# Nine unread filler matmuls fewer in the first chunks of a four-stage transformer kernel

## The diff under test

Nine of the 43 `warm` steps are taken out of TensorE's string, with their entries in the table of banks. The steps taken out are all in the first 100 us; the other steps keep their order and their banks, and the strings of the other engines stay as they were. Written with only the first stretch of the string (the rest of the diff is the same text wrapped again):

```diff
 SEQUENCE = {
     "pe": (
-        "aaaabaacdeaaffaafbbaaffgfffffhfhffffhfaaaabbaabaaaaabahbgbcbbbbidbfffffbfffffffbjhfffhfrhhcridaaaaasajas"
-        "aaaaarrgaasabaaaffaafbbbfafffffhaffffhaffafsghhtcdsfffsfffufifyzsffaaasaaahhfffaafffthjAAAAAhAraAArAAAAa"
+        "aaaabaacdeaaffaafbbaaffgfffffhfhffffhfaaaabbaabaaaaabahbgbcbbidffffffffffffjhfffhfrhhcridaaaaasajasaaaaa"
+        "rrgaasaaaaffaaffafffffhaffffhaffafsghhtcdsfffsfffufifyzsffaaasaaahhfffaafffthjAAAAAhAraAArAAAAasAAAAsBcu"
...
-            "warm": [(k,) for k in range(43)],
+            "warm": [(k,) for k in range(34)],
```

## The program it belongs to

```python
x = hidden_states                                   # (16, 256, 128) f32
x = layernorm(x + causal_attention_16_heads(x))     # A0: low-rank q and k, heads of 8
x = layernorm(x + ffn_F0(x))                        # F0: silu(x w1) * (x w2), two gelu layers of 512, w3
x = layernorm(x + attention_16_heads(x))            # A1: full attention, heads of 8
x = layernorm(x + ffn_F1(x))                        # F1: top-1 of 8 experts, each a LoRA on a shared relu layer
```

## The kernel as it stood

| | |
|---|---|
| three runs | 890.70, 891.95, 893.51 us |
| profiled execution | 890.70 us, span 889.0 us |
| TensorE matmuls busy | 861.8 us, 97% |
| VectorE busy | 700.8 us, 79% |
| ScalarE busy | 460.9 us, 52% |
| GpSimd busy | 196.4 us, 22% |
| chain that ended last | PE 69%, DVE 15%, DMA 6%, ACT 3% |
| of it `warm` (L988) | 1% |

### Profiler output for the unedited kernel

One profiled execution on the slowest core, in us unless ns is written; L12 is line 12 of the kernel. 1 busy time (PEld: TensorE's weight loads), 2 busy tenths in 40 slices (PEclk: granted clock), 3 DMA queues, 4 the chain that ended last, 5 costly groups with the idle time before them and its releaser, 6 DMA issues.

```text
span 889.0 us, 19428 instructions
## 1 busy us (share of the span) xinstructions
PE 861.8 (97%) x7168; PEld 682.1 (77%) x7168; DVE 700.8 (79%) x2490; ACT 460.9 (52%) x861; POOL 196.4 (22%) x395
## 2 busy tenths in 40 slices
PE   8999999999999999999999999999999999999997
PEld 6877788877657876788677887788766887778866
DVE  5678769778998689983998779995899859755874
ACT  2333462657556255567556546644556664571382
POOL 6331221004310141022400133021420314010211
PEclk9999999999999999999999999999999999999999
DMA  7324040412321034202232034201332022002200
GB/s 256 112 75 134 6 134 22 128 31 74 90 86 56 19 91 138 81 14 77 72 91 73 3 91 137 79 16 49 108 94 84 1 80 72 10 7 72 79 14 13
DMA packets 47983, 63.78 MB, mean 72 GB/s; under 512 B 5505, under 2 KB 41937, under 8 KB 43185
## 3 DMA queue, kind: packets, MB, share of 16 engines
q1 hardware_dynamic: 46208, 57.67, 23.0%
q10 hardware_dynamic: 1680, 4.87, 1.5%
HBM read 47.48 MB, written 14.29 MB: 69 GB/s over the span
## 4 chain that ended last, share of the span: by engine, by line
PE 69%; DVE 15%; DMA 6%; ACT 3%; issue 3%; SPq 2%; POOL 1%; ACTq 0%; POOLq 0%; DVEq 0%
PE banks L1182 22%; PE banks L1131 8%; PE banks L1113 8%; PE banks L1060 6%; DVE top L799 5%; PE banks L1238 5%; PE banks L1164 5%; DMA krow<-scratch 3%; PE banks L1001 2%; DMA qrow<-tsplit 2%; ACT prob L643 2%; PE banks L1211 2%; PE banks L988 1%; PE banks L1051 1%; PE banks L1143 1%
## 5 line engine op out<-in xcount | busy, mean ns | idle before, releaser
L643 ACT ACTIVATE prob<-banks 128x384 f32<-128x384 f32 (+1 forms) x512 | 246.4, 553 | 101.1 <-PE banks L1113 60.3
L799 DVE TENSOR_REDUCE top<-banks 128x2 f32<-128x512 f32 (+1 forms) x268 | 166.6, 678 | 12.6 <-PE banks L1060 9.6
L1113 PE MATMUL banks<-qrow,krow 75*128 75x256 bf16 x992 | 147.3, 262 | 7.4 <-DMA qrow<-tsplit 3.2
L788 DVE CUSTOM_DVE_ANT_0 banks<-banks,above 128x128 f32<-128x128 f32 x448 | 144.4, 386 | 11.0 <-PE banks L1060 5.5
L1060 PE MATMUL banks<-krow,qrow 72*128 72x256 bf16 x752 | 124.2, 273 | 4.2 <-ACT prob L643 1.9
L1131 PE MATMUL banks<-prob,v 128*32 128x256 f32 (+1 forms) x2048 | 118.9, 359 | 2.8 <-POOL prob L585 1.9
L1113 PEld LDWEIGHTS banks<-qrow,krow 75*128 75x128 bf16 x992 | 84.7, 98 | 43.9 <-ACT prob L643 12.9
L1182 PE MATMUL banks<-glu,wh 128*128 128x256 f32 x512 | 118.0, 384 | 0.2 <-DVE glu L900 0.2
L1182 PE MATMUL banks<-hid,wh 128*128 128x256 f32 x512 | 116.7, 381 | 0.0
L578 POOL TENSOR_TENSOR ln_rstd<-ln_var,minus_half 128x2 f32<-128x2 f32 x64 | 44.9, 705 | 302.2 <-DVE ln_var L879 301.8
L657 ACT ACTIVATE hid<-banks 128x512 f32<-128x512 f32 x64 | 38.1, 597 | 133.8 <-PE banks L1182 133.7
(11 more groups left out here) (125 smaller groups left out, 1189.0 us busy)
## 6 DMA issues: line engine op xcount, KB each, us to landing
qrow<-scratch SPq DMA_DIRECT2D x30, 576.0 KB
krow<-scratch SPq DMA_DIRECT2D x90, 192.0 KB
scratch<-split SPq DMA_DIRECT2D x93, 128.0 KB, 1.8
xt<-in_xt SPq DMA_DIRECT2D x16, 128.0 KB, 3.1
wh<-in_wh ACTq DMA_DIRECT2D x2, 1024.0 KB, 9.1
out<-xout SPq DMA_DIRECT2D x16, 128.0 KB, 2.2
x<-in_x SPq DMA_DIRECT2D x15, 128.0 KB, 3.1
qrow<-tsplit SPq DMA_DIRECT2D x90, 8.0 KB, 2.0
```

Of the source, the lines that this page charges most:

```text
L643: nc.scalar.activation(prob[s][:, j % 2, g, 0:wide], banks[:, b, 0:wide], ACT.Exp, scale=1.0 / float(np.sqrt(np.float32(HD))) if s == A0 e ...
L788: done = nc.vector.tensor_tensor_reduce(out=bank[:, g * wide:(g + 1) * wide], in0=bank[:, g * wide:(g + 1) * wide], in1=above[:, 2 * P - w ...
L799: nc.vector.tensor_reduce(out=dst, in_=src, axis=AX, op=ALU.max, negate=True).then_inc(maxed[s], 1)
L1113: done = nc.tensor.matmul(bank[:, kb * SEQ:(kb + 1) * SEQ - q0], krow[s][n % DEEP[s]][0:ROWSM, h, kb * P:(kb + 1) * P], qrow[s][n % DEEP[s ...
```

## On the chip

Run time went up by 0.62%.

The changed kernel takes 896.58 us where the kernel before takes 891.95 us (medians of nine runs each). The ratio is 1.0062 with a 95% interval of 1.0039 to 1.0085, which is 5.5 us (891.95 x 0.0062), between 3.5 and 7.6 us. The profiled execution took 896.33 us.

A forecast was written before the change was run, and what follows sets the result against it. No single engine paced the first 130 us throughout; TensorE had no gap from about 103 us. A gain of 0.45, perhaps 0.6 us, less at most 0.1 for new waits: 891.95 - 0.5 = 891.4 us, range 888.8 to 894.0.

The forecast's parts named there:

- the second place: Stretch at 94 to 99 us, four fillers removed; forecast as one of two emptied stretches that could each lower the clock.
- three fillers at 96 us: At 96.18 us; claimed hidden behind ScalarE's table load of 1.28 us and the exponentials after it.
- the first place: Stretch at 57 to 64 us, five fillers removed; forecast as the other emptied stretch that could lower the clock.
- the fillers cost 4.0 us of TensorE time: Nine fillers in the first 130 us, each worth about 0.45 us, together about 4.0 us of TensorE time.
- nearly all of that time was hidden in waits: Fillers at 59.06, 60 to 64 and 96.18 us: claimed off the path, their removal gaining nothing.
- the filler at 94 us would give 0.45 us: Ahead of the scores releasing ScalarE's table load at 95.65 us; removal should bring that load 0.45 us forward.
- the clock was a risk of one or two falls, at 1.7 us each: Emptied stretches at 57 to 64 and 94 to 99 us; clock loss could give 894.8 us; slower by over 0.3%: 0.22.
- a stretch at 260 us: Source of the clock loss: after TensorE was busy 3.51 of 5 us, clock 0.91 then 0.75, together 1.7 us.
- the rivals: Experiments' alternatives for the loss, no chances given: new waits of other engines, or the fillers' place in the order.

## Looking back

### Why the prediction was wrong

**The measured outcome comes from TensorE's clock.** With the nine filler products gone, the granted clock falls from 2.4 to 1.2 GHz for about 7 us from 64 us on and for about 10 us from 101 us on. The steps behind the two falls start 2.7 us and a further 4.6 us late, and the kernel ends 5.6 us later in span (894.6 against 889.0 us); by the timed runs it is 0.62% slower (0.39 to 0.85%). The timed executions bear this out: the two falls leave a mean granted clock of at most 0.990, and 24 of 26 executions of the changed kernel had no more, but only 5 of 71 of the kernel before. The means, 0.987 and 0.996, are some 8 us of clock apart, enough for the whole loss. With the fillers of the second place alone left out, the projection at 120 us came 4.7 us late, all behind a fall of the clock, and the kernel took 1.0104 of the time before (1.0055 to 1.0152). The three fillers at 96 us alone did the same: 3.9 us there, ratio 1.0069 (1.0028 to 1.0109). With those of the first place alone left out, only the first of the two falls came in the trace, worth 2.9 us at 72 us, and the time was 1.0022 (0.9990 to 1.0055); in three of twelve timed executions the clock was too high for even this fall (0.997 or 0.998, where it leaves 0.996).

**That the fillers cost 4.0 us of TensorE time: right.** They were 36 of TensorE's records, four for each filler in some 0.45 us, and all 36 are gone.

**That nearly all of that time was hidden in waits: right, more so than forecast.** Without the fillers TensorE waits 1.13 us instead of 0.23 us ahead of the output projection, and three new waits of about 0.35 us stand at 60 to 64 us; the value products behind them start at 64.59 us against 64.57 us. The three at 96 us became a wait of 1.15 us for ScalarE's exponentials.

**That the filler at 94 us would give 0.45 us: wrong.** It stood ahead of the scores that release ScalarE's table load, and the chain of waits passes through it; I took that for being on the path. But the scores behind it need a bank that ScalarE frees after its gelu, and without the filler they waited 0.47 us for that. With this filler alone left out nothing had moved at 120 us, and the time was 1.0001 of before (0.9961 to 1.0041). The scores started 0.85 us after those ahead of them, with the filler and without it: a chain names one of several things that end at nearly the same time.

**That the clock was a risk of one or two falls, at 1.7 us each, with 891.4 us as the likeliest time: the step that failed.** The sum put the clock at nothing. The mechanism was named as the strongest way to the slow side, at 894.8 us, but as a chance; both places were named, from an emptied stretch of the same kind, but the weight and the size were wrong. It was the rule for the place at 96 us: the fall came in all four kernels whose three products there were gone or cut to 4 columns (profiled once each), and in none of the seven other executions that were profiled. The fall behind 64 us came in both kernels without the five first fillers and in none of the nine others. And the size was taken from a stretch at 260 us, as the clock share that was lost there (1.7 us), where the two new falls cost 2.7 and 4.6 us in start times. The new waits are short, none above 1.15 us, and earlier gaps of 1.03 and 1.51 us in the kernel before had passed without a fall: the length of a single wait did not tell which stretch would lose the clock. The Trainium skill, "TensorE: Matmul & The Clock Gate", section "A second HAM failure mode: psum-queue depth-cycling", tells of a kernel whose short idle spells between groups of matmuls, not one long wait, made the clock go up and down; the traces here agree, with waits of 1.13, 0.34, 0.36 and 0.35 us ahead of the first fall.

**Steps and waits were not the cause at the second place.** With all nine fillers kept in place but cut to 4 of 128 columns, each still took the same time (0.50 us for four records), so order, waits and busy time stayed as before; the clock still fell behind 96 us, for a loss of 3.9 us at 120 us, and the kernel took 1.0065 of the time (1.0029 to 1.0102), with a mean granted clock of 0.986. At the first place the clock stayed up in its one trace: there the thin fillers were enough, and the case against the rivals rests on the timing of the delay: the products start on time (64.59 against 64.57 us) and then take 1.51 us instead of 0.86 us. That the short products take as long agrees with the Trainium skill, same page, section "LDWEIGHTS (loading the stationary operand)", by which a weight load's time goes with its own columns: the loads here were of 128 columns still, at 192 ns (by the section's formula an estimated 107 ns; the trace decides).

**What stays open.** With only the two fillers at 58 us left out, which stood in a wait for VectorE, the kernel took 1.0061 of the time (1.0026 to 1.0096), and with the one at 94 us out as well 1.0109 and 1.0073, while a control with all fillers measured 1.0012 (0.9987 to 1.0037). The traces of these kernels have no fall up to 120 us but falls later, at 224, 265, 470 or 852 us for instance; near 265 and 470 us the profiled execution of the kernel before fell too. The clock is less than half of this loss: the mean granted clock of the timed executions was 0.9932 without the two against 0.9946 of the kernel before beside them, and in the second measurement without the three 0.9942 against 0.9966: some 1 and 2 us of clock where the ratios make 5.4 and 6.5 us. The traces show where more of it went: between 50 and 880 us TensorE waited 6.7 us for DMAs without the two and 8.8 and 7.5 us without the three, against 3.2 us in the control. But the kernel before has 5.5 us of such waits in its trace and the one without the first five fillers, only 0.22% slower, 7.4 us. So that missing fillers lengthen these waits isn't shown, and why two fillers at 58 us should matter stays open. The two falls near the removed fillers explain the delay up to 120 us; the split of the whole 0.62% between them and later falls is not settled, and the parts don't add up to the whole (0.22% and 1.04% against 0.62%, intervals of 0.2 to 0.5% each side).

### What to carry to other kernels

A product that nobody reads can be worth its place when it stands in a wait: before it is taken out, look not only at whether its time is hidden but at what is left for TensorE in that stretch without it, and price the products behind it at half the clock. After such a change compare the granted clock first, of both traces stretch by stretch and of all timed executions; a TensorE that does less and is busy for longer (861.8 to 867.6 us here) gives the cause away. A link of the chain of waits is worth nothing by itself: look for what else ends within the link's length of it, here ScalarE's release of a bank.

### What the runs showed of the hardware that was not expected

The kernel before runs with falls of its own, and not the same in each execution. Its profiled execution had two, at 264 and 472 us; the control, the same program, was profiled with a clock of 1.00 up to 880 us and had a span of 883.6 us against 889.0 us. Here is its page:

```profile
span 883.6 us, 19428 instructions
...
PE 858.8 (97%) x7168; PEld 680.6 (77%) x7168; DVE 700.5 (79%) x2490; ACT 461.3 (52%) x861; POOL 196.7 (22%) x395
```

The two falls account for 2.3 us (the step at 274.54 us) and 1.7 us (that at 486.85 us) of these 5.4 us. So a kernel at a mean clock of 0.996 still has some 4 us in it that only the clock decides.

What a fall costs in start times is not simply the clock it takes. The two falls behind the removed fillers cost less: 2.7 us for 6.8 us at half speed, which is 3.4 us of clock, and 4.6 us for 10.2 us, which is 5.1 us. The fall at 264 us in the kernel before cost more: 2.3 us for 3.4 us at half speed, 1.7 us of clock. Over the whole kernel the last projection of the changed trace comes 11.0 us after that of the control, with 13.7 us of clock lost up to there and about the same waits for DMAs (2.9 and 3.2 us).
